# Order of TensorE's and VectorE's work in the group loop, four column groups for the attended products, and expert rows by transposing DMA

**Profiler page.** One profiled execution on the slowest core, in us unless ns is written; L12 is line 12 of the kernel. 1 busy time (PEld: TensorE's weight loads), 2 busy tenths in 40 slices (PEclk: granted clock), 3 DMA queues, 4 the chain that ended last, 5 costly groups with the idle time before them and its releaser, 6 DMA issues.

```text
span 1291.7 us, 31970 instructions
## 1 busy us (share of the span) xinstructions
PE 1118.0 (87%) x11080; PEld 937.9 (73%) x11097; DVE 783.8 (61%) x1914; ACT 402.4 (31%) x828; POOL 360.0 (28%) x391
## 2 busy tenths in 40 slices
PE   4897889898888888888888867189999999999995
PEld 3785767677777767676676746168988898889885
DVE  2304577757767787768767763445656666666662
ACT  1463233323323332334234312033222223333331
POOL 4100212313222332233223222313333333333333
PEclk9898888989898999989989976589999999999998
DMA  7593303321332233213321356653332323232332
GB/s 277 168 339 132 107 28 113 131 73 57 130 107 67 88 130 110 94 57 130 114 90 64 124 195 221 207 168 52 51 50 46 50 48 50 43 52 46 49 51 25
DMA packets 65076, 133.51 MB, mean 103 GB/s; under 512 B 6320, under 2 KB 54256, under 8 KB 57488
## 3 DMA queue, kind: packets, MB, share of 16 engines
q1 hardware_dynamic: 45104, 108.56, 24.8%
q0 software_dynamic: 14496, 19.18, 9.0%
q10 hardware_dynamic: 5440, 5.28, 1.3%
HBM read 73.64 MB, written 59.36 MB: 103 GB/s over the span
## 4 chain that ended last, share of the span: by engine, by line
PE 42%; issue 32%; POOL 12%; DMA 5%; another core or an unknown queue 4%; DVE 2%; SPq 1%; ACT 1%; POOLq 0%; DVEq 0%; ACTq 0%
PE bank L536 40%; POOL rows_by_expert L483 4%; DMA rows_by_expert<-rows,pos_u 4%; POOL shift L461 4%; PE bank L838 1%; POOL rows L474 1%; POOL rows L472 1%; POOL rstd L466 1%; DMA w_all<-w_split 1%; DMA rows_by_expert<-pad_row 1%; DVE w_all L1172 1%; DVE w_all L1160 0%; DMA out<-ys,srows 0%; DVE w_all L1192 0%
## 5 line engine op out<-in xcount | busy, mean ns | idle before, releaser
L536 PE MATMUL bank<-w_all 32*128 32x64 f32 (+5 forms) x6016 | 495.0, 294 | 62.3 <-DVE w_all L1192 17.7
L536 PEld LDWEIGHTS bank<-w_all 32*128 32x128 f32 (+4 forms) x6016 | 393.9, 169 | 152.1 <-issue 58.8
L1076 ACT ACTIVATE stage<-bank,b_all 128x256 f32<-128x256 f32 x312 | 130.6, 470 | 290.1 <-PE bank L536 290.1
L536 PE MATMUL bank<-sxt,w_all 128*128 128x256 f16 x1872 | 213.6, 275 | 4.0 <-issue 2.9
L536 PE MATMUL bank<-w_all,hid_s 128*128 x1872 | 210.8, 273 | 1.8 <-issue 0.8
L536 PEld LDWEIGHTS bank<-sxt,w_all 128*128 x1872 | 184.4, 99 | 27.0 <-issue 4.4
L536 PEld LDWEIGHTS bank<-w_all,hid_s 128*128 128x128 f16 x1872 | 181.0, 98 | 23.9 <-issue 3.4
L525 POOL DMA_INDIRECT out<-ys,srows x78 | 123.2, 1579 | 32.6 <-issue 30.9
L461 POOL TENSOR_TENSOR shift<-row_max,diag_ones 128x512 bf16<-128x512 f32 x64 | 67.8, 1080 | 222.7 <-DVE row_max L1248 171.3
L1460 DVE CAST hid_s<-stage 128x512 f16<-128x512 f32 x156 | 66.8, 428 | 75.5 <-ACT stage L1076 70.8
L1462 DVE TENSOR_TENSOR hid_s<-stage,hid_s 128x512 f16<-128x512 f32 x156 | 108.1, 693 | 5.4
(11 more groups left out here) (162 smaller groups left out, 1071.9 us busy)
## 6 DMA issues: line engine op xcount, KB each, us to landing
stage<-fw SPq DMA_DIRECT2D x16, 1024.0 KB, 6.8
z_weights<-w_all SPq DMA_DIRECT2D x8, 2048.0 KB, 8.4
w_all<-z_weights SPq DMA_DIRECT2D x16, 1024.0 KB, 4.7
w_split<-hid_s SPq DMA_DIRECT2D x16, 1024.0 KB, 4.9
w_all<-w_split SPq DMA_DIRECT2D x8, 2048.0 KB, 7.8
srows<-rows_by_expert SPq DMA_DIRECT2D x39, 265.0 KB, 2.7
w_all<-x_t SPq DMA_DIRECT2D x16, 256.0 KB, 3.0
out<-acc ACTq DMA_DIRECT2D x16, 256.0 KB, 2.3
```

The lines of the kernel that those rows point to most:

```text
L536: return nc.tensor.matmul(o, l, r, start=first, stop=last, skip_group_check=True)
L1076: last = A(hid[:, f, :], bank[n][:, (f % 2) * TB:(f % 2 + 1) * TB], ACT.Gelu_apprx_tanh, scale=1.0 / W_SCALE, bias=b1_all[:, bass.ds(e, 1) ...
```

**Old kernel.**

| | before |
|---|---|
| median of 3 runs | 1295.38 us (1292.63 to 1298.51) |
| profiled execution, its own time | 1293.72 us |
| span of the profile | 1291.7 us |
| PE busy | 1118.0 us (87%) |
| DVE busy | 783.8 us (61%) |
| ACT busy | 402.4 us (31%) |
| POOL busy | 360.0 us (28%) |

**Task.**

```python
def reference(x, cond_8, ...):                      # x: [64, 64, 256] float32
    x = x + attn(cond(x, cond_8))                   # decayed linear attention, 16 heads of 16
    x = x + ffn(cond2(x, cond_8))                   # softmax attention, then 8 experts, top 2
    return x

def attn(x):                                        # per head: state = state * lam + k v^T ; y = q state
    ...
    return y @ o_w.T

def ffn(x):
    h = layernorm(x); x = x + softmax_attention(h) @ Wo
    m = layernorm(x)
    probs = softmax(m @ Wg); wts, idx = top_k(probs, 2); wts = wts / sum(wts)
    h1 = gelu(einsum('td,edf->etf', m, W1) + b1)    # F = 1024
    ye = einsum('etf,efd->etd', h1, W2) + b2
    return x + sum(wts * ye[idx])
```

**Modification.**

1. `groups` on TensorE: `conditioned(i)` stands ahead of `context_to_features(g)`. `decay_second` is split: `second_norm(g)` (transposes of the second norm) comes right behind its first product, then `keys(i)`, `first_norm(h)`, `queries(i)`, `gating(g)`. The waits on the shared bank 5 change places with them, and so do the two copies on ScalarE. `less_maximum(h, 0)` and `(h, 1)` stand ahead of `output_projection(i)`.
2. `attended` goes over all four column groups in turn, and waits for all four masked score tiles at once instead of for two and two.
3. `route(g)` on VectorE stands ahead of `keep_x1t(i)`.
4. An expert tile comes by four transposing DMAs of 256 rows by 128 features straight into `sxt` (now four slots) and one small DMA for gates and numbers. TensorE's transposes and VectorE's `keep_xt` are gone.

```diff
             def load(i, k):
...
-                sp.dma_start(srows[:, k, :, :].bitcast(I32),
-                             xs[bass.ds(row, TB), :].rearrange("(n p) w -> p n w", p=P)).then_inc(s[f"srows_in{k}"], 16)
+                for q in range(2 * CH):
+                    sp.dma_start(sxt[:, k, q, :], xs[bass.ds(row, TB), q * P // 2:(q + 1) * P // 2].bitcast(F16),
+                                 transpose=True).then_inc(s[f"rows_in{k}"], 16)
+                sp.dma_start(tails[:, k, :, :].bitcast(I32),
+                             xs[bass.ds(row, TB), G_AT // 2:ROW // 2].rearrange("(n p) w -> p n w", p=P)).then_inc(s[f"rows_in{k}"], 16)
...
+            def keys(i):
                 project(bank[1], wk_s, y0t).then_inc(s["k_ready"], 1)
+
+            def queries(i):
                 project(bank[2], wq_s, y0t).then_inc(s["q_ready"], 1)
...
             def attended(i):
-                for two in range(2):
-                    wait("s_kept", i * NR + 2 * two + 2)
-                    for c in range(CH):
-                        for b in range(GB):
-                            for r in range(2 * two, 2 * two + 2):
-                                last = mm(...)
+                wait("s_kept", i * NR + NR)
+                for c in range(CH):
+                    for b in range(GB):
+                        for r in range(NR):
+                            last = mm(...)
...
                 if begin:
                     lora(i)
+                    conditioned(i)
                 if finish:
                     context_to_features(g)
-                if begin:
-                    conditioned(i)
-                if finish:
                     context_projection(g)
...
+                if finish:
+                    second_norm(g)
+                if begin:
+                    keys(i)
                 first_norm(h)
+                if begin:
+                    queries(i)
                 if finish:
-                    second_norm(g, h)
                     gating(g)
...
                 by_key(h)
+                less_maximum(h, 0)
+                less_maximum(h, 1)
                 if begin:
                     output_projection(i)
-                less_maximum(h, 0)
-                less_maximum(h, 1)
...
-            def transposes(i, k):
-                wait(f"srows_in{k % UNROLL}", (i + k // UNROLL) * 16 + 16)
-                ...
             def up(i, k, e, first):
-                x = sxt[:, k % 2, :, :]
+                x = sxt[:, k, :, :]
...
-                wait("xt_kept", j + 1)
+                wait(f"rows_in{k}", i * ROWS_IN + ROWS_IN)
...
                     up(i, k, e[k], first)
-                    if tiles == UNROLL or k + 1 < tiles:
-                        transposes(i, k + 1)
...
+                if finish:
+                    keep_second_norm(g)
                 keep_norm(h)
                 if finish:
-                    keep_second_norm(g)
                     put_out(g)
...
+                if finish:
+                    route(g)
                 if begin:
                     keep_x1t(i)
-                if finish:
-                    route(g)
...
-            def keep_xt(i, k, first):
-                ...
-                V.tensor_copy(sxt[:, k % 2, :, :], tbank[k % 2][:, :, :]).then_inc(s["xt_kept"], 1)
```

More of the change, by code:

```diff
@@ L77, in bass_adaln_attn_ffn @@
         bank = [ctx.enter_context(nc.psum_tensor(f"bank{i}", [P, 512], F32)) for i in range(8)]
-        tbank = [b[:, :].bitcast(F16).rearrange("p (q t) -> p q t", t=TB) for b in bank[6:8]]
         w_all = sb("w_all", [P, E, 2, 2, W2_AT], F16)
@@ L233, in bass_adaln_attn_ffn @@
         b2_rows = sb("b2_rows", [P, E, D])
-        id_h = sb("id_h", [P, P], F16)
-        srows = sb("srows", [P, UNROLL, ST, ROW], F16)
-        sxt = sb("sxt", [P, 2, 2 * CH, TB], F16)
+        tails = sb("tails", [P, UNROLL, ST, ROW - G_AT], F16)
+        sxt = sb("sxt", [P, UNROLL, 2 * CH, TB], F16)
         hid = stage[:, :].rearrange("p (f t) -> p f t", f=FC)
@@ L247, in bass_adaln_attn_ffn @@
                  "logits_kept ex_made stage_in high_made split_made split_out m_made rows_made ranks_ready ranks_kept pos_made scattered acc_out "
-                 "w_in pads_out tables_made zero_rows t_ready xt_kept h_ready h_kept hid_split hi_made "
+                 "w_in pads_out tables_made zero_rows h_ready h_kept hid_split hi_made "
                  "ye_ready y_biased ye_kept added ").split()
-        names += [f"srows_in{k}" for k in range(UNROLL)]
+        names += [f"rows_in{k}" for k in range(UNROLL)]
         names += [f"prep_out{r}" for r in range(RING)]
         s = {n: sem(n) for n in names}
+        ROWS_IN = (2 * CH + 1) * 16
         CONSTS = 16
@@ L525, in add @@
                         G.indirect_dma_start(out=out[:, :],
-                                             out_offset=bass.IndirectOffsetOnAxis(ap=srows[:, k, st, ID_AT:ID_AT + 2].bitcast(U32), axis=0),
+                                             out_offset=bass.IndirectOffsetOnAxis(ap=tails[:, k, st, ID_AT - G_AT:ROW - G_AT].bitcast(U32), axis=0),
                                              in_=ys[:, st, :], in_offset=None, compute_op=ALU.add).then_inc(s["added"], 16)
@@ L621, in attended @@
             def attended(i):
-                for two in range(2):
-                    wait("s_kept", i * NR + 2 * two + 2)
-                    for c in range(CH):
-                        for b in range(GB):
-                            for r in range(2 * two, 2 * two + 2):
-                                last = mm(bank[1][32 * r:32 * r + 32, (c * GB + b) * T:(c * GB + b + 1) * T],
-                                          v_decay[:, b, c * NR + r, 0:PV], s_decay[:, r, c, b, :], True, True)
+                wait("s_kept", i * NR + NR)
+                for c in range(CH):
+                    for b in range(GB):
+                        for r in range(NR):
+                            last = mm(bank[1][32 * r:32 * r + 32, (c * GB + b) * T:(c * GB + b + 1) * T],
+                                      v_decay[:, b, c * NR + r, 0:PV], s_decay[:, r, c, b, :], True, True)
                 last.then_inc(s["y_ready"], 1)
@@ L637, in x1_to_tokens @@
             def x1_to_tokens(i):
-                wait("mt_kept", i)
                 wait("ht_kept", i + 1)
@@ L674, in first_norm @@
                 wait("hn1_made", i * NT + NT)
+                wait("mt_kept", i)
                 to_features(bank[5], hn[:, 0, :, :]).then_inc(s["ht_ready"], 1)
@@ L740, in context_projection, with second_norm @@
                 project_tokens(bank[4], fo_s, ctx_t).then_inc(s["wo_ready"], 1)
-            def second_norm(i, h):
+            def second_norm(i):
                 wait("m_made", i + 1)
-                wait("ht_kept", h + 1)
                 to_features(bank[5], m_tm).then_inc(s["mt_ready"], 1)
@@ L809, in _ @@
             decay_second(0)
+            keys(0)
+            queries(0)
             wait("cond_spread", 1)
@@ L824, in _ @@
             context_projection(NG - 1)
-            second_norm(NG - 1, NG - 1)
+            second_norm(NG - 1)
             gating(NG - 1)
@@ L890, in body @@
                         down(i, k - 1, e[k - 1], first and k == 1)
-            transposes(0, 0)
             body(0, True)
@@ L1115, in _ @@
             V.tensor_copy(pid[:, :], pid_u[:, :])
-            V.tensor_copy(id_h[:, :], ident[:, :])
             V.tensor_copy(tile_j[:, :], tile_ku[:, :])
@@ L1470, in keep_y @@
                         wait("added", (j + 1 - ST) * 16)
-                    gate = srows[:, k % UNROLL, st, G_AT:ID_AT].bitcast(F32)[:, bass.ds(e, 1)]
+                    gate = tails[:, k % UNROLL, st, 0:ID_AT - G_AT].bitcast(F32)[:, bass.ds(e, 1)]
                     b2_row = b2_rows[:, bass.ds(e, 1), :].rearrange("p o w -> p (o w)")
@@ L1484, in body @@
                         split_hidden(i, k, n, first)
-                    if tiles == UNROLL or k + 1 < tiles:
-                        keep_xt(i, k + 1, first)
                     if not (first and k == 0):
@@ L1490, in _ @@
             wait("split_out", NG * 16)
-            keep_xt(0, 0, True)
             body(0, True)
```

**After the run.** New time over old: 0.9881, so faster.

The kernel after takes 1276.58 us (median of 4 runs, 1274.79 to 1279.54) against 1294.01 us for the kernel before: a ratio of 0.9881, with a 95% interval from 0.9838 to 0.9923. The forecast was 1235 us in a range of 1215 to 1262 us. Ratios are of fast runs: one execution of the kernel with the scores computed three times, 1281.25 us, counts as slow and is not in its ratio.

What follows compares the result with a forecast made beforehand. TensorE was taken to bound both stretches, loop and expert stage. About 45 us from the loop (3.0 us a pass) plus 17.6 us from the expert stage, about 62 us, gave 1233 us; predicted 1235 us, 1215 to 1262 us in 8 of 10 cases.

Steps and rivals of the forecast that it cites:

- The attended products wait longer and run four abreast: Loop: attended products wait for four masked tiles in place of two, then run four abreast; counted as nothing.
- The new order takes 2.6 us of TensorE's waits out of each pass: Loop on TensorE: projection, keys and queries fill waits, 1.40 + 1.20 + 0.75 - 0.75 = 2.6 us a pass.
- the exposed context copy: Loop: ScalarE's copy of the context is no longer hidden, taken as 0.75 us a pass against the gain.
- Eight transposes of 0.45 us a tile leave TensorE's path: Expert stage: without eight transposes ahead of 10.48 us of matmuls, 39 tiles lose 39 x 0.45 = 17.6 us.
- VectorE's copy: Expert stage: VectorE's copy was taken as already hidden, so the sum gave its removal no gain of its own.
- The first tile's five issues: Expert stage start: the first load has five issues instead of one, about paid back by VectorE's copy that goes.
- Routing earlier and the output projection under the exponentials: Loop: earlier routing on VectorE and the output projection under the exponentials give perhaps 0.4 us a pass, an estimate.
- The strongest way to the other side: Expert stage: five serial transfers of 2.7 us make a tile 13.5 us, 100 us more, 1350 us; slower given 0.16.

**Why the prediction was wrong.**

The change gained only 1.2% because one of its parts took back what another gave; what is left is the expert stage. The transposing transfers alone, in the kernel before, gave a ratio of 0.9886, against 0.9881 for everything. With the attended products put back to two halves, everything else of the change took 1231.29 us, where the transfers alone took 1273.53 us on the same chip: the new order of the loop was worth 42 us. The four column groups behind one wait cost as much: 0.9881 - 0.9555 = 0.0326 of 1294 us, 42 us, in the changed kernel, and 43 us (1338.15 against 1294.8 us) put alone into the kernel before. They cost it by a longer wait and the half clock behind it.

These are the means of the 14 full passes of each trace. The time lost to the clock is an estimate, (1 - granted clock) x pass; the rest is TensorE's work at full speed.

| kernel | pass, us | waits | granted clock | lost to the clock | rest |
|---|---|---|---|---|---|
| before | 43.5 | 5.7 | 0.93 | 3.0 | 34.8 |
| before, transposing transfers alone | 43.1 | 5.8 | 0.94 | 2.6 | 34.7 |
| before, four column groups alone | 46.2 | 6.9 | 0.87 | 6.0 | 33.3 |
| the whole change | 43.4 | 5.8 | 0.90 | 4.3 | 33.3 |
| the whole change, attended products in two halves | 40.3 | 4.4 | 0.97 | 1.2 | 34.7 |
| the whole change, gate logits copied earlier | 40.8 | 4.0 | 0.91 | 3.7 | 33.2 |
| the whole change, scores by query nine times | 40.5 | 3.7 | 0.98 | 0.8 | 36.0 |

- *The attended products wait longer and run four abreast; counted as nothing.* This step failed, and it is the one that made the forecast miss: it cost 42 us. Against two halves, four abreast saves about 1.4 us of work in a pass. But the wait ahead of them grew from 1.09 to 2.28 us, and TensorE came out of it at 1.2 GHz for 9.65 us in a typical pass, against 3.35 us before: the waits rose by 1.4 us and the time lost to the clock by 3.1 us a pass.
- *The new order takes 2.6 us of TensorE's waits out of each pass, and with 0.4 us more the loop gains 45 us.* The 42 us that it gave are near the forecast, but by luck, for the mechanism held only in half. The three waits of 1.40, 1.20 and 0.75 us were filled as forecast, and 0.68 us for the exposed context copy is close to the 0.75 us assumed. What the forecast left out is what TensorE meets next when it arrives earlier: the query projection needs bank 6, and VectorE frees that bank by copying the gate logits only after its 3.35 us reciprocal. TensorE now waits 1.82 us there, 25.5 us over 14 passes. So with the attended products in halves the waits fell by 1.4 us a pass, not by 3.0 us; another 1.4 us came from the clock, for which the sum had no term. With the logits copied ahead of the reciprocal, the whole change took about 29 us less (ratio 0.9660); this together with the two halves was not tried.
- *Clock.* The sum held no term for it. That the clock is a cause, and not only goes along, was shown by giving TensorE repeated products to do in the wait ahead of the attended products: with eight more copies of the scores by query, which make nothing ready earlier, the ratio was 0.9650 instead of 0.9881, about 30 us less. In one trace of the change as made, the pass from 558.50 us, with 3.4 us of low clock, took 41.3 us, and the next one, from 599.76 us with 10.2 us of low clock, took 44.2 us.
- *Eight transposes of 0.45 us a tile leave TensorE's path, 17.6 us over 39 tiles.* Right. From its first matmul to the end the stage took 448.1 us before and 428.7 us after, and a tile now takes 42.1 / 4 = 10.52 us. It is 19.4 us and not 17.6 us mainly because VectorE's copy was not hidden for the second tile, which waited 2.9 us for it before; the fifth tile's wait of 1.5 us for its rows is new.
- *The first tile's five issues are about paid back by the copy that goes.* Not quite: from SyncE's first issue to the first expert matmul it took 5.1 us before (838.53 to 843.59 us) and 7.3 us after (838.18 to 845.52 us).
- *Routing earlier and the output projection under the exponentials, 0.4 us.* The 0.54 us wait for the exponentials is gone, but 0.47 us for the next input tile came in its place.
- *The strongest way to the other side, transposing transfers one after another at 2.7 us each.* It did not come to a cost: four issues take SyncE 5.0 us of a tile's 10.5 us, the first tile's rows were there 7.1 us after its first issue, and TensorE waited for rows 1.5 us in all after the first tile.

The Trainium skill's page "TensorE: Matmul & The Clock Gate" says, in its section "HAM oscillation — how this bites in real kernels", of a kernel that waits for a DMA at every tile, that each wait drops the array's clock again, so the slow restart is paid per tile and not once. The trace agrees, with a wait on VectorE in the DMA's place: the clock was 0.50 behind the 2.28 us wait ahead of the attended products in pass after pass.

**What to carry to other kernels.**

When a reorder fills a wait, follow the engine to the next thing it will now meet early, above all a bank that another engine frees late in its own order. Price a wait on TensorE with the granted clock behind it: 1.2 us more of waiting cost about 3 us of clock per pass here, so an arrangement that starts half of the work sooner can beat one that runs all of it abreast. A wait that cannot go can be made cheaper by keeping TensorE busy in it. And measure the parts of a change one by one: here a gain of 42 us and a loss of 42 us looked like a loop in which nothing had happened.

**What the runs showed of the hardware that was not expected.**

- Repeating 32 float32 products of 32 x 64 on four row groups cost TensorE 0.27 us, and eight repeats a pass made the kernel about 30 us faster (ratio 0.9650 against 0.9881).
- The clock stayed at half for 9.65 us in which TensorE was busy for 9.28 us.
- Four column groups for the attended products behind one wait, put alone into the kernel before, made it 43 us slower (ratio 1.0328).
- A transposing transfer of 256 rows by 128 float16 features took SyncE 1.14 us to issue (median; 5.0 us for a tile's four), against 0.37 us for the plain load of the whole tile before. The Trainium skill's page "Advanced Engine Details and Errata" says, in its section "X-Bar Transpose (TRN2)", that such DMAs are as fast as regular ones. No run here shows the time of one such transfer; its issue took longer, 1.14 against 0.37 us. That stayed hidden behind 10.5 us of matmuls a tile.
